# Routed expert lists cut into 32 tiles of 256 rows and 7 of 128, in rings of six, against 30 and 11 in rings of eight

## The chip, the cores and the metric

The kernel runs on one core of one Trainium2 chip. The metric is the device time of one execution in microseconds. Besides the unprofiled runs there is one profiled execution, from which all rows below come.

## The reference, cut to what matters

`x` is 64 batches of 128 tokens with 128 features (8192 tokens), `ctx` is 64 x 77 context rows.

```python
x = x + xattn(ctx, ctx, layernorm(x), Wk, Wv, bv, Wq, bq, Wo, bo)   # one head, softmax over 77 keys
n = layernorm(x)                                                     # 8192 x 128
shared = (gelu(n @ w1s) * (n @ w2s)) @ w3s                           # 128 -> 512 -> 128
idx = argmax(n @ Wg)                                                 # one of 8 experts for each token
for e in range(8):
    y = (gelu(n @ W1[e]) * (n @ W2[e])) @ W3[e]
    final += where(idx == e, y, 0)
out = x + shared + final
```

## The kernel before, in words

**Two stages.** In the first the batches go through attention in 16 groups of four; the shared expert's products are laid between them. Each token's normalised row and its number go by an indirect DMA (line 511) into a list in HBM (`token_rows`), one list for each expert, and x plus the shared expert's part is stored to the output (line 330, `store_base`).

The second stage is the routed one. Each list is filled up to a whole block of 128 rows with padding rows, whose numbers point at dummy rows behind the output (`pad`, line 288: two of the eight pads are issued by ScalarE's queue, six by SP's). All lists together have at most 71 blocks: (8192 + 8 x 127) // 128. The program is fixed before the routing is known, so it always works through 71 blocks: 30 pairs (tiles of 256 rows) and 11 singles (128 rows). Tables `to` (first row of a tile) and `te` (its expert), which VectorE computes from the counts in lines 967 to 1023, say at run time what each tile is. What is not needed runs on spare blocks of padding.

**Order of tiles.** Every fourth tile is a single (`is_single`, `PERIOD = 4`), and so is the last, tile 40. Tile n uses slot n modulo `RING = 8` of the input buffers `row_in` and of the output buffers `row_out`. SP loads tile n + 8 once tile n's scatter has landed (line 376). Before the loop it loads tiles 0 to 7: 0 to 2 as soon as the pairs' table, the pads and the lists are there, tile 3 (a single) only after the singles' table (line 393), and with it all behind it; `store_base(NG - 2)` stands behind tile 7.

**A slot** of the software pipeline, here "slot n", does on TensorE: transpose the rows of tile n + 2 (`fetch_T`, line 1285), the up products of tile n + 1 in two halves, and between and behind these the down product of tile n.

- A pair's up product is 24 matmuls of 256 columns (lines 1299 to 1301: high part, low part and high part again), a pair's down product 8 matmuls of 128 columns (line 1332, each written as two instructions in the trace).
- A single's up product is 6 matmuls of 512 columns with rows and weights exchanged (`s_up`, lines 1312 to 1314). Its result lies the other way round and is turned by 4 transposes (`s_turn`, line 1321), and its down product is 4 matmuls.

VectorE splits the transposed rows in two (`parts`, lines 955 and 957), copies the expert's W3 (line 921, after reading the expert's number into a register), multiplies (`r_inner`, line 927; `s_inner`, line 935; for a single also the copy of the turned result, line 940), and evacuates the down product (`r_out`, line 946). ScalarE copies the expert's W1 and W2 (line 682) and does the Gelu (line 690). GpSimd scatters each 128 rows with an indirect DMA that adds to the output (line 554).

**The loop.** `run_routed` (line 293) writes out slots -1 to `RING + 1`, then loops over whole rings, then writes out the rest: with 41 tiles slots 10 to 33 are three turns of eight slots, and 34 to 40 stand behind. All engines have this loop, each with its own branch.

After the last tile the rest of the shared expert's last group follows, and SP reads the last group's rows back (line 405) when all scatters have landed; VectorE adds (line 1056), SP stores.

Of the kernel before, what the change touches and what calls it, by code (L numbers as in the profile page):

```python
# [23 lines left out]
PAIRS = 30  # L24
# [5 lines left out]
RING = 8  # L30
PERIOD = 4
# [12 lines left out]
SPARE_PAIRS = 2  # L44
SPARES = 2 * SPARE_PAIRS + SINGLES
PADS = E + SPARES
# [39 lines left out]
def xattn_moe(nc, x, ctx_t, keys_in, values_in, w1s, w2s, w3s, W1, W2, W3, out):  # L86
# [4 lines left out]
    with ExitStack() as stack:  # L91
# [45 lines left out]
        left = sb("left", [1, E])  # L137
        left_end = sb("left_end", [1, E])
        left_step = sb("left_step", [1, E])
        iota_t = sb("iota_t", [1, PAIRS])  # L140
        te_f = sb("te_f", [1, PAIRS])
        to_f = sb("to_f", [1, PAIRS])
# [48 lines left out]
        tcmp = xn[0][0:1, 0:PAIRS * E].rearrange("p (c e) -> p c e", e=E)  # L191
        tskip = xn[1][0:1, 0:PAIRS * E].rearrange("p (c e) -> p c e", e=E)
        scmp, sskip = tcmp[:, 0:SINGLES, :], tskip[:, 0:SINGLES, :]

        def pair_entries(table):
            return table[:, :].rearrange("p (c s) -> p c s", s=PERIOD)[:, 0:PAIRS // (PERIOD - 1), 0:PERIOD - 1]

# [89 lines left out]
        def pad(queue, e, row):  # L287
            queue.dma_start(rows[bass.ds(row, P), :], pads[:, e, :]).then_inc(T.padded, 16)
# [19 lines left out]
        def _(sp):  # L308
# [36 lines left out]
            for i in range(NG):  # L345
                if i + 2 < NG:
                    if i >= 1:
                        load_x(i + 2)
                    load_ctx(i + 2)
                for n in halves(i):  # L350
                    if n >= 2:
                        load_half(n)
                if 0 <= i - 4 < IN_LOOP:
                    store_base(i - 4)
                if i == 13:
                    sp.dma_start(w3[:, 0:E * NK * D].rearrange("p (s d) -> p s d", d=D),
                                 W3.rearrange("e (k p) d -> p (e k) d", p=P)).then_inc(T.w3_loaded, 16)
                if i == 14:
                    sp.wait_ge(T.padding_ready, 2)
                    sp.dma_start(out[TOK:TOK + DUMMIES, :].rearrange("(q p) d -> p q d", p=P), pads[:, :, 0:D]  # L360
                                 ).then_inc(T.dummies_zero, 16)
                    sp.dma_start(rows[LIST_ROWS:LIST_ROWS + SPARES * P, :].rearrange("(q p) c -> p q c", p=P),
                                 pads[:, E:PADS, :]).then_inc(T.spares_padded, 16)
# [20 lines left out]
            pairs_first = rows_at(to[0:1, 0:PERIOD - 1], mybir.EngineType.SP, LIST_ROWS + (SPARES - 2) * P)  # L384
# [5 lines left out]
            for k in range(PERIOD - 1):  # L390
                load_tile(tile(0, k), pairs_first[k])
            store_base(NG - 3)
            sp.wait_ge(T.single_tables, 1)
            for k in range(PERIOD - 1, RING):
                load_tile(tile(0, k))
# [7 lines left out]
            for r in range(RING):  # L403
                sp.wait_ge(scattered[r], landed(r, TILES // RING) + (16 if r == (TILES - 1) % RING else 0))
# [12 lines left out]
        def _(pool):  # L417
# [55 lines left out]
            const(nc.gpsimd.iota(iota_t[:, :], [[1, PAIRS]], base=0, channel_multiplier=0,  # L473
# [91 lines left out]
        def _(act):  # L565
# [130 lines left out]
            def slot(t, s):  # L696
                if t_has(s, 2) and s != -1:
                    if s == 1:
# [31 lines left out]
        def _(dve):  # L730
# [231 lines left out]
            def link(ins):  # L962
# [11 lines left out]
            link(nc.vector.tensor_copy(pairs_f[:, :], pair_i[:, :]))  # L974
            inner(NK * (NG - 3) + 3)
# [4 lines left out]
            link(nc.vector.tensor_tensor(tcmp, iota_t[:, :].unsqueeze(2).to_broadcast([1, PAIRS, E]),  # L980
                                         tend[:, :].unsqueeze(1).to_broadcast([1, PAIRS, E]), ALU.is_ge))
            inner(NK * (NG - 2))
            link(nc.vector.tensor_tensor(tskip, tcmp, spare[:, :].unsqueeze(1).to_broadcast([1, PAIRS, E]), ALU.mult))
# [11 lines left out]
            link(nc.vector.tensor_single_scalar(half_i[:, :], cnt_i[:, :], int(np.log2(P)), ALU.arith_shift_right))  # L995
            link(nc.vector.tensor_copy(halves_f[:, :], half_i[:, :]))
            link(nc.vector.tensor_scalar(taken[:, 1:E + 1], tend[:, :], float(PAIRS), None, ALU.min))
            link(nc.vector.tensor_tensor(taken_e[:, 0:E], taken[:, 1:E + 1], taken[:, 0:E], ALU.subtract))
            link(nc.vector.scalar_tensor_tensor(left[:, :], taken_e[:, 0:E], -2.0, halves_f[:, :], ALU.mult, ALU.add))
            link(nc.vector.tensor_tensor_scan(left_end[:, :], first_e, left[:, :], 0.0, ALU.mult, ALU.add))  # L1000
# [59 lines left out]
        def _(pe):  # L1060
# [255 lines left out]
            def s_turn(t):  # L1316
                pe.wait_ge(T.r_inner, 2 * t.n + 1)
                if not (isinstance(t.n, int) and t.n == TILES - 1):
                    pe.wait_ge(T.r_out, 2 * t.n)
                for k in range(NK):  # L1320
                    last = tr(bank[6][:, k * P:(k + 1) * P], gg[t.slot % 2][:, F + k * P:F + (k + 1) * P], ident)
                last.then_inc(T.s_turn_ps, 1)
# [86 lines left out]
```

## Time and profile before

| | us |
|---|---|
| three runs | 440.82, 442.39, 445.37 |
| median | 442.39 |
| the profiled execution | 443.87 |
| its span in the profile | 442.1 |

The span is what the profile shows of the profiled execution; its own time lies 1.8 us above that. Each row of the timeline has a start, a length, the engine, the source line, the operation and its operands (out<-in); in brackets stands how long the engine was idle before it, and for what. PEld is TensorE's weight load, which runs beside its matmuls, SPq is SP's queue of DMAs.

### The profile page before, as it was taken

To read this page: it belongs to the slowest core of one execution; us is meant where nothing else is said; L and a number is where in the kernel's file an instruction comes from. 1 tells how busy PE (TensorE), PEld (TensorE's weight loads), DVE (VectorE), ACT (ScalarE), POOL (GpSimd) and SP (SyncE) were. 2 spreads that over 40 slices of the span, in tenths; PEclk is the share of its full clock that TensorE was granted. 3 is DMA by queue.
4 is the path that set the end of the run, shared out by engine and by line. 5 is a ranking of instruction groups with operands and counts; after the bars stand their busy time and mean duration, and the time that the engine had idled before them with its cause. 6 is when DMAs were issued, how large, how long until landed. Compare 5 with 4: busy or idle time off the path is not lost.

```text
span 442.1 us, 10345 instructions
## 1 busy us (share of the span) xinstructions
PE 423.8 (96%) x3187; PEld 385.9 (87%) x3187; DVE 289.5 (65%) x815; ACT 266.3 (60%) x511; POOL 288.0 (65%) x384
## 2 busy tenths in 40 slices
PE   7887999999999999979998999999999999999997
PEld 6775788888888889869886899999999999999986
DVE  2686677667667676685667756666666666576662
ACT  2547564765566565755662576666766766676641
POOL 6788788667877777787653045656666566566661
PEclk9999999999999999989999999999999999999999
DMA  8123331343133312368922234343344343443232
GB/s 256 55 72 88 86 99 36 87 112 100 33 96 103 112 47 77 99 191 247 162 72 73 76 70 66 45 59 53 54 61 53 45 57 47 54 60 42 26 31 60
DMA packets 52827, 36.07 MB, mean 82 GB/s; under 512 B 4144, under 2 KB 48304, under 8 KB 52784
## 3 DMA queue, kind: packets, MB, share of 16 engines
q1 hardware_dynamic: 39936, 26.11, 22.5%
q0 software_dynamic: 12272, 8.89, 14.7%
q10 hardware_dynamic: 576, 0.55, 0.4%
q8 instruction: 21, 0.34, 0.3%
q14 instruction: 22, 0.18, 0.1%
HBM read 19.16 MB, written 16.36 MB: 80 GB/s over the span
## 4 chain that ended last, share of the span: by engine, by line
PE 76%; POOL 9%; DVE 5%; DMA 4%; issue 3%; SPq 1%; ACT 1%; DVEq 0%; POOLq 0%; ACTq 0%
PE bank L1176 9%; PE bank L1332 8%; PE bank L1299 7%; PE bank L1301 6%; PE bank L1300 6%; PE xy L1332 6%; PE bank L1165 5%; PE bank L1167 4%; PE bank L1166 4%; PE xy L1108 3%; POOL token_rows L511 3%; PE xy L1138 2%; DVE stage L795 2%; PE bank L1117 2%; POOL w L483 2%
## 5 line engine op out<-in xcount | busy, mean ns | idle before, releaser
L554 POOL DMA_INDIRECT y<-row_buf,res x61 | 94.7, 1552 | 61.2 <-DVE row_buf L946 39.9
L682 ACT CAST w_t<-w 128x1024 fp32r x82 | 85.3, 1044 | 9.9 <-issue 6.6
L511 POOL DMA_INDIRECT token_rows<-stage,pos x64 | 63.9, 998 | 25.5 <-issue 16.6
L1299 PE MATMUL bank<-xh,w_t 128*128 128x256 f32 x240 | 72.6, 302 | 0.1
L690 ACT ACTIVATE sge<-bank 128x512 f32<-128x512 f32 x71 | 42.4, 597 | 50.1 <-PE bank L1301 47.9
L1301 PE MATMUL bank<-xh,w_t 128*128 128x256 f32 x240 | 67.5, 281 | 0.0
L1300 PE MATMUL bank<-xl,w_t 128*128 128x256 f32 x240 | 67.3, 281 | 0.0
L607 ACT ACTIVATE sge<-bank 128x512 f32<-128x512 f32 x64 | 38.7, 604 | 43.1 <-PE bank L1167 37.7
L833 DVE TENSOR_TENSOR sg<-sge,bank 128x512 f32<-128x512 f32 x64 | 43.8, 685 | 31.5 <-PE bank L1167 20.9
L927 DVE TENSOR_TENSOR sg<-sge,bank 128x512 f32<-128x512 f32 x60 | 41.2, 686 | 35.1 <-ACT sge L690 35.0
L1176 PE MATMUL bank<-w,sg 128*128 128x128 f32 x480 | 59.8, 278 | 1.5 <-DVE sg L833 1.5
L1176 PEld LDWEIGHTS bank<-w,sg 128*128 128x128 f32 x480 | 57.7, 194 | 3.0 <-DVE sg L833 2.1
L1165 PE MATMUL bank<-parts_s,w 128*128 128x512 f32 x128 | 57.1, 446 | 3.1 <-ACT sge L607 1.7
L1167 PE MATMUL bank<-parts_s,w 128*128 128x512 f32 x128 | 50.4, 394 | 0.0
L1166 PE MATMUL bank<-parts_s,w 128*128 128x512 f32 x128 | 50.2, 392 | 0.0
L1299 PEld LDWEIGHTS bank<-xh,w_t 128*128 128x128 f32 x240 | 45.3, 189 | 0.8 <-DVE sg L935 0.8
L1300 PEld LDWEIGHTS bank<-xl,w_t 128*128 128x128 f32 x240 | 45.6, 190 | 0.0
L1301 PEld LDWEIGHTS bank<-xh,w_t 128*128 128x128 f32 x240 | 45.2, 188 | 0.0
L1332 PE MATMUL bank<-res,sg 128*128 128x128 f32 x328 | 43.4, 275 | 0.1
L1332 PEld LDWEIGHTS bank<-res,sg 128*128 128x128 f32 x328 | 40.7, 191 | 1.6 <-DVE sg L940 0.5
L1165 PEld LDWEIGHTS bank<-parts_s,w 128*128 128x128 f32 x128 | 24.1, 188 | 14.0 <-issue 6.3
L921 DVE COPY res<-w 128x512 f32 x41 | 18.1, 443 | 22.7 <-issue 17.1
(186 smaller groups left out, 872.9 us busy)
## 6 DMA issues: line engine op xcount, KB each, us to landing
res<-x SPq DMA_DIRECT2D x16, 256.0 KB, 4.0
raw<-L_ffn_W SPq DMA_DIRECT2D x16, 256.0 KB, 3.5
y<-res SPq DMA_DIRECT2D x16, 256.0 KB, 3.8
res<-token_rows SPq DMA_DIRECT2D x30, 129.0 KB, 2.3
cxT<-ctx_t SPq DMA_DIRECT2D x16, 154.0 KB, 2.9
y<-padding SPq DMA_DIRECT2D x1, 1472.0 KB, 8.1
token_rows<-stage,pos POOLq DMA_INDIRECT x64, 3.0
y<-row_buf,res POOLq DMA_INDIRECT x61, 3.3
```

The source lines that it names most:

```text
L511: nc.gpsimd.indirect_dma_start(rows, bass.IndirectOffsetOnAxis(ap=pos[g % 4][:, j:j + 1], axis=0), stage[g % STAGES][:, j * ROW:(j + 1) * ...
L554: nc.gpsimd.indirect_dma_start(out, bass.IndirectOffsetOnAxis(ap=row_in[t.slot][:, j, D:ROW].bitcast(I32), axis=0), row_out[t.slot][:, j * ...
L682: nc.scalar.copy(w12_t[t.slot % 2][:, w * 2 * F:(w + 1) * 2 * F], w12[:, bass.ds(e * (4 * F) + w * 2 * F, 2 * F)].bitcast(F32)).then_inc(T ...
L833: nc.vector.tensor_tensor(into[:, k * 512:(k + 1) * 512], sge[n % 2][:, :], shared_banks(n)[1][:, :], ALU.mult).then_inc(T.inner_ready, 1)
L1165: mm(dst, hi, shi[s % 2], start=True, stop=False)
L1166: mm(dst, hi, slo[s % 2], start=False, stop=False)
L1167: mm(dst, lo, shi[s % 2], start=False, stop=True).then_inc(done, 1)
L1176: last = mm(bank[1][:, j * D:(j + 1) * D], sg[g % 2][:, k * 512 + j * P:k * 512 + (j + 1) * P], w3[:, (E * NK + k) * D:(E * NK + k + 1) * ...
L1299: mm(dst, hi, xh[q][:, :], start=True, stop=False)
L1300: mm(dst, hi, xl[q][:, :], start=False, stop=False)
L1301: last = mm(dst, lo, xh[q][:, :], start=False, stop=True)
L1332: last = mm(bank[5 + j][:, 0:D], gg[t.slot % 2][:, k * wide + j * P:k * wide + (j + 1) * P], w3_t[t.slot % 2][:, k * D:(k + 1) * D], start ...
```

## The change

- `PAIRS` is 32, so `SINGLES` is 7 and `TILES` 39. `PERIOD` is 6: five pairs and a single, then again; the last tile, 38, is a single behind two pairs.
- `RING` is 6: input and output buffers for six tiles, SP loads tile n + 6 when tile n's scatter has landed. `run_routed` writes out slots up to 7, loops four turns of six slots (8 to 31), and writes out 32 to 38.
- With 7 singles one case would not fit: all eight lists with an odd number of blocks. VectorE finds it (the odd flags summed, compared with 8) and gives the last expert one more pair; its list is therefore padded by two blocks instead of one, and this pad is one DMA of 256 rows. There is one spare pair more; the zeroed rows are 22 blocks instead of 23.
- The block counts in halves (`half_i`, `halves_f`) are computed earlier, with the pairs; the count of single blocks left over is clipped at zero.
- SP's first loads: tiles 0 to 2, then the store of a base group, tiles 3 and 4 (pairs, which need no singles' table), tile 5 behind the singles' table, then `store_base(NG - 2)`.
- The turning of the last tile waits for the output copy of the tile before, as all the others do.

```diff
-PAIRS = 30
+PAIRS = 32
 SINGLES = (TOK + E * (P - 1)) // P - 2 * PAIRS
...
-RING = 8
-PERIOD = 4
+RING = 6
+PERIOD = 6
+FIRST_LOADS = 3
...
-SPARE_PAIRS = 2
+SPARE_PAIRS = 3
 SPARES = 2 * SPARE_PAIRS + SINGLES
-PADS = E + SPARES
+FIRST_SPARE = E + 1
+PADS = FIRST_SPARE + SPARES
+PAIR_ENTRIES = (PERIOD - 1) * SINGLES
...
-            queue.dma_start(rows[bass.ds(row, P), :], pads[:, e, :]).then_inc(T.padded, 16)
+            if e == E - 1:
+                queue.dma_start(rows[bass.ds(row, 2 * P), :].rearrange("(j p) c -> p j c", j=2), pads[:, e:e + 2, :]
+                                ).then_inc(T.padded, 16)
+            else:
+                queue.dma_start(rows[bass.ds(row, P), :], pads[:, e, :]).then_inc(T.padded, 16)
...
-            for k in range(PERIOD - 1):
+            for k in range(FIRST_LOADS):
                 load_tile(tile(0, k), pairs_first[k])
             store_base(NG - 3)
-            sp.wait_ge(T.single_tables, 1)
-            for k in range(PERIOD - 1, RING):
+            for k in range(FIRST_LOADS, RING):
+                if k == PERIOD - 1:
+                    sp.wait_ge(T.single_tables, 1)
                 load_tile(tile(0, k))
             store_base(NG - 2)
...
             link(nc.vector.tensor_copy(pairs_f[:, :], pair_i[:, :]))
+            link(nc.vector.tensor_single_scalar(half_i[:, :], cnt_i[:, :], int(np.log2(P)), ALU.arith_shift_right))
+            link(nc.vector.tensor_copy(halves_f[:, :], half_i[:, :]))
+            link(nc.vector.scalar_tensor_tensor(left[:, :], pairs_f[:, :], -2.0, halves_f[:, :], ALU.mult, ALU.add))
+            link(nc.vector.tensor_reduce(odd[:, :], left[:, :], AX.X, ALU.add))
+            link(nc.vector.tensor_scalar(odd[:, :], odd[:, :], float(E), None, ALU.is_ge))
+            last_e = pairs_f[:, E - 1:E]
+            link(nc.vector.tensor_tensor(last_e, last_e, odd[:, :], ALU.add))
             inner(NK * (NG - 3) + 3)
...
-            link(nc.vector.tensor_single_scalar(half_i[:, :], cnt_i[:, :], int(np.log2(P)), ALU.arith_shift_right))
-            link(nc.vector.tensor_copy(halves_f[:, :], half_i[:, :]))
...
+            link(nc.vector.tensor_scalar(left[:, :], left[:, :], 0.0, None, ALU.max))
...
             def s_turn(t):
                 pe.wait_ge(T.r_inner, 2 * t.n + 1)
-                if not (isinstance(t.n, int) and t.n == TILES - 1):
-                    pe.wait_ge(T.r_out, 2 * t.n)
+                pe.wait_ge(T.r_out, 2 * t.n)
```

**TensorE at the start of the loop.** Before, the first slot of the loop transposes two blocks and goes on with the up product of a single; `bank` and `xy` are PSUM, `w_t` the expert's weights:

```order
L1332 MATMUL xy<-res,sg 128x128 x4
L296 UNCONDITIONAL_BRANCH
L296 ISA
L1285 MATMUL xy<-identwg,res 128x128 x2
L1350 ISA
L1307 REGISTER_ALU
L1308 ISA
L1312 MATMUL bank<-w_t,xh 128x512
```

In the changed kernel the same place reads:

```order
L1347 MATMUL xy<-res,sg 128x128 x4
L304 UNCONDITIONAL_BRANCH
L304 ISA
L1301 MATMUL xy<-identwg,res 128x128 x2
L1365 ISA
L1307 REGISTER_ALU
L1309 ISA
L1315 MATMUL bank<-xh,w_t 128x256
```

The turn of the loop is moved from the slot with a single's up product to a slot with a pair's; the single's comes two slots later.

**TensorE at the last tile.** Before, the last two tiles are singles (L1312 to L1314 the last one's up product, L1321 the turning, L1165 the shared expert):

```order
L1312 MATMUL bank<-w_t,xh 128x512
L1313 MATMUL bank<-w_t,xh 128x512
L1314 MATMUL bank<-w_t,xl 128x512
L1321 MATMUL xy<-identwg,sg 128x128 x4
L1312 MATMUL bank<-w_t,xh 128x512
L1313 MATMUL bank<-w_t,xh 128x512
L1314 MATMUL bank<-w_t,xl 128x512
L1332 MATMUL bank<-res,sg 128x128 x4
L1321 MATMUL xy<-identwg,sg 128x128 x4
L1165 MATMUL bank<-parts_s,w 128x512
```

Now the last single stands behind a pair:

```order
L1328 MATMUL bank<-w_t,xh 128x512
L1329 MATMUL bank<-w_t,xh 128x512
L1330 MATMUL bank<-w_t,xl 128x512
L1347 MATMUL bank<-res,sg 128x128 x4
L1328 MATMUL bank<-w_t,xh 128x512
L1329 MATMUL bank<-w_t,xh 128x512
L1330 MATMUL bank<-w_t,xl 128x512
L1347 MATMUL xy<-res,sg 128x128 x4
L1336 MATMUL xy<-identwg,sg 128x128 x4
L1181 MATMUL bank<-parts_s,w 128x512
```

Between the two halves of the last up product stands a down product of the pair instead of the turning of a single, and the last turning (L1336) comes right behind the pair's second down product.

**VectorE, the tables.** Before, between two products of the shared expert (L833):

```order
L833 TENSOR_TENSOR sg<-sge,bank 128x512
L972 SCALAR_TENSOR_TENSOR cnt_i<-bank,start_e 1x8
L973 TENSOR_SCALAR pair_i<-cnt_i 1x8
L974 CAST pairs_f<-pair_i 1x8
L833 TENSOR_TENSOR sg<-sge,bank 128x512
```

In the changed kernel, up to the same product (L843):

```order
L983 TENSOR_SCALAR pair_i<-cnt_i 1x8
L984 CAST pairs_f<-pair_i 1x8
L985 TENSOR_SCALAR half_i<-cnt_i 1x8
L986 CAST halves_f<-half_i 1x8
L987 SCALAR_TENSOR_TENSOR left<-pairs_f,halves_f 1x8
L988 TENSOR_REDUCE odd<-left 1x1
L989 TENSOR_SCALAR odd<-odd 1x1
L991 TENSOR_TENSOR pairs_f<-pairs_f,odd 1x1
L843 TENSOR_TENSOR sg<-sge,bank 128x512
```

Six small operations are put ahead of that product, two of them moved up from behind the pairs' table.

## Rows read from the trace of the kernel before

**Rows 1.** The page: the span, and the engines' busy time.

```profile
span 442.1 us, 10345 instructions
PE 423.8 (96%) x3187; PEld 385.9 (87%) x3187; DVE 289.5 (65%) x815; ACT 266.3 (60%) x511; POOL 288.0 (65%) x384
```

**Rows 2.** Busy time by windows: slots 8 to 11, 14, 15, then slots 0 to 38.

```profile
core 0: us, PE busy (x) PEld busy (x) DVE busy (x) ACT busy (x) POOL busy (x), PEclk, DMA share, GB/s
289.38:294.23 4.85, 4.85 (x44) 4.85 (x43) 2.95 (x8) 3.18 (x4) 2.17 (x2) 1.00 0.40 54
294.23:298.98 4.75, 4.75 (x44) 4.75 (x43) 2.70 (x8) 3.17 (x4) 3.08 (x3) 1.00 0.37 47
298.98:302.38 3.40, 3.40 (x26) 3.10 (x25) 2.65 (x7) 3.03 (x4) 2.47 (x2) 1.00 0.33 58
302.38:307.06 4.68, 4.66 (x41) 4.42 (x39) 3.17 (x8) 2.65 (x4) 3.09 (x2) 1.00 0.44 57
316.66:320.06 3.40, 3.40 (x26) 3.13 (x25) 2.84 (x7) 3.11 (x4) 2.55 (x2) 1.00 0.32 58
320.06:324.44 4.38, 4.38 (x40) 4.38 (x39) 2.88 (x8) 2.65 (x4) 3.26 (x2) 1.00 0.44 60
...
254.46:424.84 170.38, 170.32 (x1413) 166.69 (x1411) 110.60 (x263) 117.97 (x147) 103.95 (x67) 1.00 0.38 52
```

**Rows 3.** Waits of TensorE, 256 to 420 us: total, times, longest.

```profile
PEld bank L1299 <- DVE sg L935: 0.8, 3, 0.3
```

**Rows 4.** Timeline of VectorE: a single's product in slots 10 and 14.

```profile
302.06 0.67 DVE L935 TENSOR_TENSOR sg<-sge,bank 128x512 f32<-128x512 f32 x1
...
319.43 0.69 DVE L935 TENSOR_TENSOR sg<-sge,bank 128x512 f32<-128x512 f32 x1
```

**Rows 5.** Timeline of VectorE while it makes the tables.

```profile
238.09 0.69 DVE L833 TENSOR_TENSOR sg<-sge,bank 128x512 f32<-128x512 f32 x1 [1.78 <-PE bank L1167]
...
241.78 0.17 DVE L987 TENSOR_SCALAR to<-to_f 1x30 int32<-1x30 f32 x1
...
243.54 0.15 DVE L995 TENSOR_SCALAR half_i<-cnt_i 1x8 int32<-1x8 int32 x1
...
245.07 0.16 DVE L1004 TENSOR_SCALAR left_step<-left_step 1x8 f32<-1x8 f32 x1
```

**Rows 6.** Waits of SP's queue, 225 to 442 us: the last one before the loads.

```profile
SPq L389 <- DMA token_rows<-padding: 1.3, 1, 1.3
```

**Rows 7.** Timeline of SP's queue and TensorE: the first loads and what follows.

```profile
245.22 1.58 SPq L380 DMA_DIRECT2D res<-token_rows  x3
...
247.58 0.41 PE L1285 MATMUL xy<-identwg,res 128*128 128x128 f32 x2 [0.76 <-DMA res<-token_rows]
```

**Rows 8.** DMA issues, 262 to 420 us: count, size, median us to landing.

```profile
res<-token_rows SPq DMA_DIRECT2D x24, 129.0 KB, 2.3
y<-row_buf,res POOLq DMA_INDIRECT x55, 3.3
res<-token_rows SPq DMA_DIRECT2D x9, 64.5 KB, 1.9
```

**Rows 9.** Timeline of GpSimd and SP: tile 8's last scatter, tile 16's load.

```profile
295.93 1.54 POOL L554 DMA_INDIRECT y<-row_buf,res  x1 [0.77 <-issue]
...
299.34 5.14 SPq L380 DMA_DIRECT2D res<-token_rows  x2
```

**Rows 10.** The scatters (line 554), whole run.

```profile
DMA to landing us min/median/max: 3.2/3.3/4.8
```

**Rows 11.** Timeline of TensorE and VectorE at the last tiles.

```profile
423.24 0.48 PE L1312 MATMUL bank<-w_t,xh 128*128 128x512 f32 x1
...
428.27 0.60 PE L1321 MATMUL xy<-identwg,sg 128*128 128x128 f32 x4
...
424.28 0.69 DVE L935 TENSOR_TENSOR sg<-sge,bank 128x512 f32<-128x512 f32 x1
...
425.12 0.29 DVE L946 COPY row_buf<-xy 128x128 f32<-128x128 f32 x1
```

More of the change, by code:

```diff
@@ L137, in xattn_moe @@
         left = sb("left", [1, E])
+        odd = sb("odd", [1, 1])
         left_end = sb("left_end", [1, E])
         left_step = sb("left_step", [1, E])
-        iota_t = sb("iota_t", [1, PAIRS])
-        te_f = sb("te_f", [1, PAIRS])
-        to_f = sb("to_f", [1, PAIRS])
+        iota_t = sb("iota_t", [1, PAIR_ENTRIES])
+        te_f = sb("te_f", [1, PAIR_ENTRIES])
+        to_f = sb("to_f", [1, PAIR_ENTRIES])
         te = sb("te", [1, ENTRIES], I32)
@@ L190, in xattn_moe @@
         ws_raw = sg[1][:, 0:2 * F]
-        tcmp = xn[0][0:1, 0:PAIRS * E].rearrange("p (c e) -> p c e", e=E)
-        tskip = xn[1][0:1, 0:PAIRS * E].rearrange("p (c e) -> p c e", e=E)
+        tcmp = xn[0][0:1, 0:PAIR_ENTRIES * E].rearrange("p (c e) -> p c e", e=E)
+        tskip = xn[1][0:1, 0:PAIR_ENTRIES * E].rearrange("p (c e) -> p c e", e=E)
         scmp, sskip = tcmp[:, 0:SINGLES, :], tskip[:, 0:SINGLES, :]
         def pair_entries(table):
-            return table[:, :].rearrange("p (c s) -> p c s", s=PERIOD)[:, 0:PAIRS // (PERIOD - 1), 0:PERIOD - 1]
+            return table[:, :].rearrange("p (c s) -> p c s", s=PERIOD)[:, :, 0:PERIOD - 1]
         def single_entries(table):
@@ L362, in _ @@
                     sp.dma_start(rows[LIST_ROWS:LIST_ROWS + SPARES * P, :].rearrange("(q p) c -> p q c", p=P),
-                                 pads[:, E:PADS, :]).then_inc(T.spares_padded, 16)
+                                 pads[:, FIRST_SPARE:PADS, :]).then_inc(T.spares_padded, 16)
             store_base(NG - 4)
@@ L383, in _ @@
             sp.wait_ge(T.pair_rows, 1)
-            pairs_first = rows_at(to[0:1, 0:PERIOD - 1], mybir.EngineType.SP, LIST_ROWS + (SPARES - 2) * P)
+            pairs_first = rows_at(to[0:1, 0:FIRST_LOADS], mybir.EngineType.SP, LIST_ROWS + (SPARES - 2) * P)
             sp.wait_ge(T.spares_padded, 16)
@@ L403, in _ @@
             for r in range(RING):
-                sp.wait_ge(scattered[r], landed(r, TILES // RING) + (16 if r == (TILES - 1) % RING else 0))
+                last = TILES // RING * RING + r
+                sp.wait_ge(scattered[r], landed(r, TILES // RING) + (0 if last >= TILES else 16 if last == TILES - 1 else 32))
             sp.dma_start(b4(y_last), out_v[:, group(NG - 1), :]).then_inc(T.last_read, 16)
@@ L472, in _ @@
             const(nc.gpsimd.memset(taken_e[:, E:E + 1], float(SPARE_PAIRS)))
-            const(nc.gpsimd.iota(iota_t[:, :], [[1, PAIRS]], base=0, channel_multiplier=0,
+            const(nc.gpsimd.iota(iota_t[:, :], [[1, PAIR_ENTRIES]], base=0, channel_multiplier=0,
                                  allow_small_or_imprecise_dtypes=True))
@@ L697, in slot @@
                 if t_has(s, 2) and s != -1:
-                    if s == 1:
+                    if s == PERIOD - 3:
                         act.wait_ge(T.single_tables, 1)
@@ L979, in _ @@
             link(nc.vector.tensor_scalar(spare[:, :], pairs_f[:, :], -1.0, float(PAD_TILES), ALU.mult, ALU.add))
-            link(nc.vector.tensor_tensor(tcmp, iota_t[:, :].unsqueeze(2).to_broadcast([1, PAIRS, E]),
-                                         tend[:, :].unsqueeze(1).to_broadcast([1, PAIRS, E]), ALU.is_ge))
+            link(nc.vector.tensor_tensor(tcmp, iota_t[:, :].unsqueeze(2).to_broadcast([1, PAIR_ENTRIES, E]),
+                                         tend[:, :].unsqueeze(1).to_broadcast([1, PAIR_ENTRIES, E]), ALU.is_ge))
             inner(NK * (NG - 2))
-            link(nc.vector.tensor_tensor(tskip, tcmp, spare[:, :].unsqueeze(1).to_broadcast([1, PAIRS, E]), ALU.mult))
+            link(nc.vector.tensor_tensor(tskip, tcmp, spare[:, :].unsqueeze(1).to_broadcast([1, PAIR_ENTRIES, E]), ALU.mult))
             link(nc.vector.tensor_reduce(to_f[:, :], tskip, AX.X, ALU.add))
```

## The prediction

> **What bounds the kernel now.** I read the page first, then the waits of TensorE, then windows of one slot each, then the timeline at the two ends of the routed stage. On the page the reader is to see that TensorE is busy 96% of the span and the next engine 65% [rows 1]. Busy is modelled, so I don't rest on it: the waits of TensorE between 256 and 420 us have a single row, 0.8 us in three pieces [rows 3]. In the routed stage nothing but TensorE's own instructions sets the time, and its granted clock is 1.00, the upper level (2.4 GHz), in all windows. ScalarE and VectorE are busy some 3.2 and 2.9 us of a slot of 4.85, GpSimd under 3.3 [rows 2].
>
> So the stage can be added up slot by slot [rows 2]. There are four kinds:
> - A, 4.85 us: a pair's up product beside a pair's down product, two blocks transposed;
> - B, 4.75: the same, one block transposed;
> - C, 3.40: a single's up product beside a pair's down product;
> - D, 4.38: a pair's up product beside the turning and down product of a single. Where D follows the first slot of a loop turn it is 4.68.
>
> A ring of four is A + B + C + D = 17.38. Check: slots 0 to 38 are nine of these, then A, B and a C with one block transposed (3.30), 169.32; three late D add 0.8; together 170.1. The window measures 170.38 [rows 2], so the method is 0.26 short over the stage.
>
> **Tiles.** A single costs 17.38 less 3 x 4.85, about 2.8 us; a pair 4.85, or 2.43 a block. The change turns four singles into two pairs: 4 x 2.83 - 2 x 4.85 = 1.6 us gone, all of it on TensorE and so on the path.
>
> **Loop turns.** The three waits are on line 935, VectorE's product of a single [rows 3]. In slot 10, the first of a turn, it starts 3.08 us after the slot's begin (302.06 - 298.98), in slot 14 2.77 us (319.43 - 316.66) [rows 2, 4]. The operations around a loop's begin make VectorE late by 0.3 us, and the next up product waits for just this instruction, with no slack: a D of 4.68 against one of 4.38. After the change turns begin in slots 8, 14, 20 and 26, all with a pair's up product; the single's comes two slots later. There VectorE has 2.9 us of work in 4.85, so 0.3 us is made up. Value taken: 3 x 0.27 = 0.8 us gone, 0 new. Bounds: nothing new, or each of four turns costs 0.3 in its new place, 1.1 us.
>
> The Trainium skill (Advanced Engine Details and Errata, Control Flow Timing) gives a compare-and-branch about 0.11 us, which speaks against four turns instead of three. This trace does not show it on TensorE: slot 10, behind the loop's entry, and slot 14, inside it, both take 3.40 us [rows 2]. By the page the sum would be 0.1 us worse.
>
> **The last tile.** Now the last single stands behind a pair. From the begin of slot 37 its first half and a down product take about 1.6 us (half of C). Counted from the second half's first matmul, VectorE's product starts at +1.04 (424.28 - 423.24), and the copy of the pair's second down product at +1.88, ending at +2.17 [rows 11]. The last turning newly waits for this copy, because both use one bank, and nothing is left to put between: it starts near 1.6 + 2.17 + 0.15 = 3.9 us, where it could at 3.2. Behind it on TensorE stand the shared expert's last products and the end, so these 0.7 us count. They are no loss against before, where two singles in a row wait for each other about as long.
>
> Sum on TensorE, from slot 0 to the last turning. Before 428.27 - 254.46 = 173.81 [rows 2, 11]. After: six rings of 3A + B + C + D = 27.08, so 162.48; slot 36 is a B, 4.75; then 3.9; and the method's 0.26: 171.4. The difference is 2.4 us, the tiles' 1.6 and the turns' 0.8. What follows the last turning is unchanged: the same shared products, then the read of the last rows behind the scatters. GpSimd's scatter of the last tile comes behind that of the pair's second half, which by then has had four microseconds.
>
> **The start.** The first load goes out at 245.22; SP last waited 1.3 us for the pads [rows 6, 7], and TensorE stood idle 0.76 us for this load [rows 7]. Whatever delays the last pad delays everything. The last pad now has two blocks, and it is the last that SP issues. Loads of two blocks land in 2.3 us, of one in 1.9 [rows 8]: 0.4 us later. I take 0.4. Bounds: 0 (the last byte is not what is waited for) and 1.9 (as if a whole transfer stood behind).
>
> By the Trainium skill (DMA: Bandwidth & Descriptors, Anatomy of one DMA) a DMA costs some 2 us whatever its size and its bytes at 436 GB/s, which makes the second block 0.15 us. The rows say 0.4 [rows 8]. By the page the whole would be 0.25 us faster.
>
> **Tables.** Small operations follow each other at 0.19 us (nine from 243.54 to 245.23) [rows 5]. Six more stand ahead of the product at 238.09, which today waits 1.78 us for TensorE [rows 5]: 1.2 us goes in. The three wider operations before the pairs' rows grow with 280 elements instead of 240, together 0.1 to 0.2; the rows are ready at 242.1 instead of 241.95, three microseconds ahead of the first load. Behind, two operations go and one comes. Cost nothing; if the cover were gone, at most 1.2 us, a price I keep for the range only.
>
> **Ring of six.** The chain is: tile n is scattered, the scatter lands, SP loads tile n + 6, slot n + 4 transposes it. For tile 8 the last scatter starts 6.55 us after slot 8 (295.93 - 289.38), lands 3.3 later, tile 16's load goes out at 299.34 and takes 2.3 [rows 2, 8, 9]: 12.3 us from the slot's begin. Four slots in a row of the new order are at least A + B + C + D = 17.4 us. Five are left over. Before it was six slots; nothing waited, and nothing will. At the start `store_base(NG - 2)` no longer stands behind tiles 6 and 7, so the first scatter starts half a microsecond earlier if anything.
>
> **Sum.** -2.4 + 0.4 = -2.0 us. The span goes from 442.1 to 440.1, the profiled execution from 443.87 to 441.9. The median of the three runs, 442.39, lies 1.5 below the profiled execution; the same step from it gives 440.4. That is 0.45%. A measurement of this kernel tells about 1% (4.4 us) from no change, so most likely it shows little.
>
> **Rivals.**
> 1. The loop turns cost in their new place. For it: VectorE is late at each turn's begin, and a pair slot also has a load of the expert's number there. Against: 2 us of idle time in each such slot. Four times 0.27 back: -0.9 us, 441.5.
> 2. The ring of six runs dry: slower. Place: the transposes of slot n + 4. It decides once scatter and load together take over 5 us more than here; the longest landing of a scatter was 4.8 us, the median 3.3 [rows 10], so none came near. Its price would be that four slots take as long as the chain, some 20 us instead of 18.1 on average, 2 us in each of nine stretches: +18 with the gain of 2 off, 458. A ring that is dry only at its first lap would cost 2 to 5 us once: 443 to 445.
> 3. The change doesn't do what it says: a pair in a long row of pairs is dearer than in threes, because ScalarE or GpSimd fall behind over five and catch up in the single's slot. GpSimd scatters twice a slot, 2 x 1.54 = 3.1 us of 4.85 [rows 9]; there is slack in every slot, not only at the single. If it were so the 1.6 us would be gone: 442.
> 4. The pad is free and the last turning stalls less: -3, 439.4.
>
> **Chances.** The forecast 0.58, rival 1 0.18, rival 2 0.06, rival 3 0.10, rival 4 0.08. The range is 437.8 to 443.2: rivals 1, 3 and 4 lie in it, with about 1.5 us on either side for the spread of medians (the runs lie between 440.8 and 445.4); rival 2 is left out. Faster by over 1% (below 438.0) needs rival 4 and a lucky median: 0.07. Slower by over 1% is rival 2: 0.05. Within 1%: 0.88.
>
> **What would show it.** Windows over one ring in the middle should read 27.1 us, the pair slots 4.85, the same at a turn's begin; the waits of TensorE should lose their row on the single's product. TensorE's idle time before the first transposes should be 1.1 to 1.2 us instead of 0.76, the last turning should stand about 0.7 us behind the end of the pair's last down product. The forecast is wrong if TensorE waits for a load of `row_in` in the routed stage, if a pair slot takes over 4.9, or if the first load goes out later than 246.

## The result, and the profile after

| | before | changed |
|---|---|---|
| median, us | 442.44 (4 runs, 440.82 to 445.37) | 437.24 (4 runs, 437.16 to 437.81) |
| ratio, 95% interval | | 0.988 (0.984 to 0.992) |
| the profiled execution, its span | 443.87, 442.1 | 437.24, 435.4 |

The forecast was 440.4, with a range that ended at 437.8. The change is faster by 5.2 us, where 2.0 were forecast. Two later measurements, described below, put it at 3.3 and 3.7 us, at 0.992 of before both times. So two questions stand: why about 3.6 and not 2.0, and why the first set showed 5.2. The ratios leave out executions over 1.5% above the fastest of their kernel, of which there are two, both in the changed kernel's second measurement and one of them the profiled one.

The head of the page of the changed kernel, beside [rows 1]:

```profile
span 435.4 us, 10320 instructions
## 1 busy us (share of the span) xinstructions
PE 417.9 (96%) x3195; PEld 381.8 (88%) x3195; DVE 285.7 (66%) x810; ACT 263.0 (60%) x507; POOL 288.3 (66%) x384
```

The share of TensorE is the same 96%: it is still the engine that sets the time, and it is busy 5.9 us less. How these are spread over the span the page doesn't say. For that, one ring in the middle of the routed stage and the whole stage, by windows, beside [rows 2]: slots 12, 13 and 14 are pairs with two blocks transposed (12 begins directly behind the single's slot), 15 a pair with one, 16 the single's up product, 17 the single's down product.

```profile
core 0: us, PE busy (x) PEld busy (x) DVE busy (x) ACT busy (x) POOL busy (x), PEclk, DMA share, GB/s
305.58:310.41 4.83, 4.83 (x45) 4.83 (x44) 2.94 (x8) 3.19 (x4) 2.07 (x2) 1.00 0.42 57
310.41:315.21 4.80, 4.80 (x44) 4.80 (x43) 2.92 (x8) 3.18 (x4) 3.08 (x3) 1.00 0.34 41
315.21:320.02 4.81, 4.81 (x45) 4.81 (x43) 3.06 (x8) 3.19 (x4) 2.57 (x2) 1.00 0.37 55
320.02:324.72 4.70, 4.70 (x44) 4.70 (x42) 2.67 (x8) 3.18 (x4) 3.60 (x3) 1.00 0.33 44
324.72:328.11 3.39, 3.39 (x26) 3.13 (x25) 2.83 (x7) 3.02 (x4) 2.61 (x2) 1.00 0.50 75
328.11:332.48 4.37, 4.37 (x41) 4.37 (x40) 2.89 (x8) 2.75 (x4) 3.22 (x2) 1.00 0.46 61
251.67:421.83 170.16, 169.69 (x1439) 167.50 (x1438) 108.92 (x258) 115.34 (x144) 106.10 (x69) 1.00 0.38 52
```

And the same stretch, slot 0 to the last turning, before the change:

```profile
254.46:428.27 173.81, 173.64 (x1431) 169.18 (x1430) 112.86 (x267) 118.57 (x148) 106.77 (x69) 1.00 0.39 52
```

The reader is to see that the stage shrank by 3.65 us (forecast 2.4), and that the ring takes 26.90 us where the forecast wrote 27.08. Every pair slot is 0.02 to 0.05 shorter than its counterpart before, the clock being 1.00 in both. Nothing in the diff touches what a pair slot does.

The two executions differ at two more places. TensorE's first transposes of the routed stage stand at 244.82, against 247.58 [rows 7]: 2.76 us earlier, ahead of everything that was forecast. From the last turning to the end it is 13.57 against 13.83. Together 3.65 + 2.76 + 0.26 = 6.67, and with the 0.03 between the first transposes and slot 0 the whole difference of the spans, 6.7. The 13.83 is that execution's own: in two further traces of kernels that share this end it is 13.51 and 13.48, so nothing changed there.

The waits of TensorE in the routed stage (250 to 425 us) are two views. Its weight load:

```profile
PEld xy L1336 <- DVE sg L945: 0.6, 1, 0.6
PEld bank L1347 <- DVE sg L937: 0.3, 1, 0.3
```

and its matmuls:

```profile
PE xy L1336 <- DVE row_buf L956: 0.5, 1, 0.5
```

The row on a single's product at the turns [rows 3] is gone, and no row names a load of `row_in`. What is left are the last turning and, in slot 37, the weight load of the last pair's down product, once each.

### The profile page after: what moved, and what is told of

Read it like the earlier page. It is cut to its first block, busy times and chain, and to the rows that moved or that the text cites. A ratio compares the mean times of both kernels' runs of the same rounds, so it can differ in the third digit from the quotient of the medians.

```text
span 435.4 us, 10320 instructions
## 1 busy us (share of the span) xinstructions
PE 417.9 (96%) x3195; PEld 381.8 (88%) x3195; DVE 285.7 (66%) x810; ACT 263.0 (60%) x507; POOL 288.3 (66%) x384
## 4 chain that ended last, share of the span: by engine, by line
PE 74%; POOL 10%; DMA 6%; DVE 4%; issue 3%; SPq 1%; ACT 1%; POOLq 0%; DVEq 0%; ACTq 0%
PE bank L1192 9%; PE bank L1347 8%; PE bank L1315 7%; PE bank L1316 7%; PE bank L1317 7%; PE xy L1347 7%; PE bank L1181 5%; PE bank L1183 4%; PE bank L1182 4%; PE xy L1124 2%; PE xy L1154 2%; PE bank L1133 2%; DMA raw<-L_ffn_W 2%; POOL row_buf L466 2%; DVE stage L805 2%
## 5 line engine op out<-in xcount | busy, mean ns | idle before, releaser
L564 POOL DMA_INDIRECT y<-row_buf,res x65 | 101.1, 1555 | 64.9 <-DVE row_buf L956 39.0
L692 ACT CAST w_t<-w 128x1024 fp32r x78 | 81.6, 1047 | 10.7 <-issue 7.8
L1315 PE MATMUL bank<-xh,w_t 128*128 128x256 f32 x256 | 77.1, 301 | 0.0
L1316 PE MATMUL bank<-xl,w_t 128*128 128x256 f32 x256 | 71.5, 279 | 0.0
L1317 PE MATMUL bank<-xh,w_t 128*128 128x256 f32 x256 | 71.4, 279 | 0.0
L937 DVE TENSOR_TENSOR sg<-sge,bank 128x512 f32<-128x512 f32 x64 | 43.9, 686 | 37.9 <-ACT sge L700 37.8
L843 DVE TENSOR_TENSOR sg<-sge,bank 128x512 f32<-128x512 f32 x64 | 43.8, 685 | 30.1 <-PE bank L1183 20.7
L1182 PE MATMUL bank<-parts_s,w 128*128 128x512 f32 x128 | 50.2, 392 | 0.0
L1315 PEld LDWEIGHTS bank<-xh,w_t 128*128 128x128 f32 x256 | 48.3, 189 | 0.0
L1316 PEld LDWEIGHTS bank<-xl,w_t 128*128 128x128 f32 x256 | 48.3, 189 | 0.0
L1317 PEld LDWEIGHTS bank<-xh,w_t 128*128 128x128 f32 x256 | 48.1, 188 | 0.0
L1347 PE MATMUL bank<-res,sg 128*128 128x128 f32 x312 | 41.2, 275 | 0.0
L1347 PEld LDWEIGHTS bank<-res,sg 128*128 128x128 f32 x312 | 38.5, 191 | 0.9 <-DVE sg L937 0.3
L1347 PE MATMUL xy<-res,sg 128*128 128x128 f32 x256 | 33.7, 274 | 0.0
```

Of the source, the lines that this page charges most:

```text
L564: nc.gpsimd.indirect_dma_start(out, bass.IndirectOffsetOnAxis(ap=row_in[t.slot][:, j, D:ROW].bitcast(I32), axis=0), row_out[t.slot][:, j * ...
L692: nc.scalar.copy(w12_t[t.slot % 2][:, w * 2 * F:(w + 1) * 2 * F], w12[:, bass.ds(e * (4 * F) + w * 2 * F, 2 * F)].bitcast(F32)).then_inc(T ...
L937: nc.vector.tensor_tensor(gg[t.slot % 2][:, half * F:(half + 1) * F], ge[half][:, :], bank[UP_BANKS[half][1]][:, :], ALU.mult).then_inc(T. ...
L1182: mm(dst, hi, slo[s % 2], start=False, stop=False)
L1315: mm(dst, hi, xh[q][:, :], start=True, stop=False)
L1316: mm(dst, hi, xl[q][:, :], start=False, stop=False)
```

## The experiments

Each kernel was also run with a profile, and in each trace three lengths were read from the timeline of TensorE: when the routed stage's first transposes begin, from slot 0 to the last turning ("the stage"), and, where it says something, the rest. A median of ten runs settles about 1.5 us here, a stage in a trace less than 0.1, as the first two experiments show.

**1. Both kernels again.** No edit.

> The kernel before, unchanged, for a second trace. The profile of before that the prediction rests on shows its first transposes of the routed stage at 247.58 us, the changed kernel's at 244.82. Theory A (most of this 2.8 us is one execution differing from another, in the arrival of the first loads and in a clock that fell near 195 us): this trace shows the first transposes at 244.5 to 246.5, pair slots of 4.85 and a stage of 173.8 from slot 0 to the last turning. Theory B (the change itself moved it): 247 to 248 again. If the pair slot reads 4.81 here too, the slot's 0.04 us is also a matter of the execution; if it reads 4.85, it belongs to the change.

> The changed kernel, unchanged, for a second trace and an interval. Both theories: ratio 0.987 to 0.991; pair slots 4.81, the stage from slot 0 to the last turning 170.2. Theory A lets the first transposes vary by a microsecond or more between executions, theory B holds them at 244.8.

Before: 442.89 (10 runs), ratio to the other runs of before 1.001 (0.997 to 1.005). Changed: 439.81 (10 runs), 0.992 (0.988 to 0.995), where 0.987 to 0.991 had been expected. A third measurement of the changed kernel followed with the last batch:

> The changed kernel, unchanged, in more rounds. From the parts as measured so far (tiles 1.8, loop turns 0.85, place of the weights 1.0, pads -0.2, a shorter zeroing 0.1): 3.6 us below before, ratio 0.992. If the first comparison was the truer one: 0.988.

439.99 (9 runs) against 443.68, 0.992 (0.988 to 0.995). The first set of four, all between 437.16 and 437.81, was a lucky one: the other runs lie between 437.35 and 444.53. The mean granted clock that is on record for each execution says where the luck lay. It was 1.000 in three of the first four executions of the changed kernel, but in only three of the nineteen later ones, and in 22 of 74 of the kernel before. Executions at 1.000 alone have a median of 437.3 us (6 of the changed kernel) and 441.1 (22 of before), 3.8 apart; at 0.992 it is 439.8 (8) and 442.9 (21), 3.1 apart. The clocks of before in the first set aren't on record, but its times, 440.82 to 445.37, are those of a mixture. So that set compared a mixture with executions of the changed kernel that were mostly at 1.000.

The traces, with those of the other experiments (the runs on record in batches come from three chips, and the changed kernel's stage is the same on all three):

| kernel | first transposes | stage |
|---|---|---|
| before; again | 247.58; 248.22 | 173.81; 173.72 |
| changed; again; third | 244.82; 252.45; 248.16 | 170.16; 170.15; 170.12 |
| before, loop from slot 9 | 247.43 | 172.91 |
| before, W1/W2 384 bytes down | 246.43 | 172.85 |
| before, ring of four | 245.87 | 251.34 |
| changed, W1/W2 384 bytes up | 246.06 | 171.07 |
| before, padding zeroed in pieces | 244.35 | 173.76 |
| changed, padding zeroed in pieces | 243.98 | 170.12 |
| the same, W1/W2 384 bytes down | 244.03 | 170.99 |
| the same, W1/W2 128 bytes up | 244.14 | 170.98 |

(The 252.45 is of the execution of 444.53 us, the longest of the changed kernel; only its stage is read.) The stage repeats within 0.1 us, so its 3.65 are the change's. The first transposes move by over 3 us from execution to execution of one kernel (244.82 and 248.16), so the 2.76 of the first pair are not. Theory A was right in this, but the trace of before did not come out as it said: 248.22, where it had expected 244.5 to 246.5.

**2. The loop turns.** In the kernel before, the loop starts one slot earlier, so that a turn begins with slot 9 and the single's product stands behind its first slot. This should take the wait of [rows 3] away and nothing else.

```
-        first = RING + 2
+        first = RING + 1
```

> The kernel before with its loop begun one slot earlier, so that turns begin in slots 9, 17 and 25 with a pair's up product and the single's comes one slot later. The forecast's step on loop turns: the three waits on the single's product go, the stage from slot 0 to the last turning falls by 0.8 us to 173.0. Rival: each turn costs the same in its new place, the stage stays at 173.8.

The stage took 172.91 us, 0.85 less than the mean of the two traces of before (173.77). Three windows: slot 12, the D slot 15, which before took 4.38, and the stage.

```profile
306.60:311.46 4.86, 4.86 (x45) 4.86 (x44) 2.94 (x8) 3.18 (x4) 2.10 (x2) 1.00 0.40 57
319.61:323.99 4.38, 4.38 (x40) 4.38 (x39) 2.88 (x8) 2.65 (x4) 3.26 (x2) 1.00 0.48 61
254.31:427.22 172.91, 172.79 (x1431) 169.13 (x1430) 113.33 (x267) 119.10 (x148) 107.28 (x69) 1.00 0.39 52
```

The six D slots inside the loop were 4.38 or 4.39, those next to a turn too, and the wait's row was gone. (The three outside the loop take 4.44 or 4.45, as before.) The pair slots kept their price (4.86 here). The median, 442.43 (0.999, 0.995 to 1.002), can't show so little. The term "three late D, 0.8" is right, and it is separate from the shorter pair slots.

**3. The place of a buffer.** What else could shorten a pair slot? The diff changes the sizes of several small buffers (the padding is 516 bytes a partition shorter, the tables a little longer), and every buffer allocated behind them moves. The copies of W1 and W2, `w_t` in the rows, which a pair's up product reads as the stationary operand and a single's as the moving one, begin at byte 194,912 of each partition instead of 195,296 (this follows from the order and sizes of the allocations in the kernel). They are the last buffer allocated, so 384 bytes put in front of them in the changed kernel move them alone, to where they lay before:

```
+        shift = sb("shift", [P, 96])
```

> The changed kernel with an unused 384 bytes ahead of the two buffers that hold the expert's W1 and W2, so that they lie where they lay before (byte 195296 of a partition instead of 194912). Theory (the pair slot's 4.81 us instead of 4.85 comes from where these buffers lie, a side effect of smaller tables and one block of padding less): pair slots back at 4.85, the stage from slot 0 to the last turning at 171.2 to 171.4 instead of 170.2. Rival (it comes from the ring of six or the order of tiles): 4.81 and 170.2 stay.

```profile
307.22:312.07 4.85, 4.85 (x44) 4.85 (x43) 2.95 (x8) 3.18 (x4) 2.08 (x2) 1.00 0.41 57
312.07:316.89 4.82, 4.82 (x44) 4.82 (x43) 2.93 (x8) 3.18 (x4) 3.08 (x3) 1.00 0.35 41
321.71:326.45 4.74, 4.74 (x43) 4.74 (x42) 2.69 (x8) 3.18 (x4) 3.65 (x3) 1.00 0.32 45
252.94:424.01 171.07, 170.59 (x1440) 168.32 (x1438) 109.02 (x258) 115.20 (x144) 106.21 (x69) 1.00 0.38 51
```

The stage is 171.07, 0.9 more than the changed kernel's and 0.1 under what was expected, and the windows (slots 12, 13, 15, the stage) have 4.85, 4.82 and 4.74 where it had 4.83, 4.80 and 4.70. The same from the other side, the kernel before with `te` and `to` allocated elsewhere, which moves its W1 and W2 down by 384 bytes:

```
-        te = sb("te", [1, ENTRIES], I32)
-        to = sb("to", [1, ENTRIES], I32)
...
+            te = eb("te", [1, ENTRIES], I32)
+            to = eb("to", [1, ENTRIES], I32)
```

> The kernel before with its two tile tables (384 bytes) laid elsewhere, so that the buffers of W1 and W2 lie at byte 194912, as in the changed kernel. Theory: pair slots 4.81 instead of 4.85, the stage 172.6 to 172.8 instead of 173.8. Rival: 4.85 and 173.8 stay.

```profile
305.65:310.48 4.83, 4.83 (x44) 4.83 (x43) 2.94 (x8) 3.19 (x4) 2.06 (x2) 1.00 0.40 59
310.48:315.18 4.70, 4.70 (x43) 4.70 (x42) 2.68 (x8) 3.19 (x4) 3.09 (x3) 1.00 0.33 42
318.58:322.94 4.36, 4.36 (x40) 4.36 (x39) 2.87 (x8) 2.65 (x4) 3.25 (x2) 1.00 0.44 60
253.35:426.20 172.85, 172.61 (x1432) 168.27 (x1430) 112.86 (x267) 118.74 (x148) 106.76 (x69) 1.00 0.38 52
```

4.83 and 4.70 in the old kernel too (slots 12, 13, 15, the stage), and 0.9 us less in all. The medians, 439.97 (0.996, 0.993 to 0.999) and 442.64 (1.000, 0.997 to 1.004), are too coarse for this; taken alone, the second would even speak against it. The traces decide, because the slots move one by one and in both kernels alike, and because the 0.9 us are nine times what the stage's length varies from trace to trace.

Is it "lower is faster"? Two more places, both on the kernel of experiment 6 below, one execution each:

> The kernel of e7 with its tile tables laid elsewhere, so that the W1/W2 buffers lie another 384 bytes lower, at byte 194528. Theory (the exact position decides, by which neighbours are read at once): the pair slot is at one of the two levels, 4.81 or 4.85, and the stage between 170.1 and 171.4. Rival (lower is faster, in proportion): pair slots of 4.77, the stage at 169.2.

> The kernel of e7 with the W1/W2 buffers 128 bytes higher, at byte 195040. Theory (exact position): one of the two levels, 170.1 or 171.1. Rival (in proportion to the shift): a third of the way, 170.4.

At byte 194,528 the stage was 170.99, at 195,040 it was 170.98:

```profile
250.99:421.97 170.98, 170.50 (x1439) 168.23 (x1438) 108.97 (x258) 115.21 (x144) 106.18 (x69) 1.00 0.38 51
```

Both are the slow level, so it isn't monotonic: of 194,528, 194,912, 195,040 and 195,296 only 194,912 is fast. Two of these kernels, the one with 384 bytes and the one with 128 bytes put in front, move nothing but the W1/W2 buffers; where the two tables are laid elsewhere, the attention stage's buffers and the tables move too. So it is the place of W1/W2 that matters. By what rule stays open. Modulo 256 the fast place is 96 and the three slow ones are all 224, which is a thing to try next and, from four places, no rule. What is shown is two levels 0.9 us apart, reached from both kernels.

**4. The ring.** The theory of rival 2 was that a ring runs dry when the chain from a slot's begin to its row in the ring (12.3 us) and what hangs on it outlast the slots that it has for it. Six buffers can't show this, four can:

```
-RING = 8
+RING = 4
```

> The kernel before with a ring of four instead of eight, the order of tiles unchanged; it measures when a ring runs dry. The forecast's chain (scatter, landing, load: 12.3 us from a slot's begin, wanted two slots later) is then longer than two slots (7.8 to 9.6 us): the stage becomes 20 times about 12.4 us, some 250 us instead of 173.8, and TensorE waits for loads in every other slot. If the chain is overrated, the stage stays below 200 us, and the ring of six had more than five microseconds left.

519.9 us (one run). The stage took 251.3 us. Its waits (250 to 505 us):

```profile
PEld xy L1285 <- DMA res<-token_rows: 52.9, 19, 3.7
PE xy L1285 <- DMA res<-token_rows: 49.3, 19, 3.5
```

Weight load and matmul stand in the same 19 stalls, for the load that tile n + 4 needs, some 50 us in all and none over 3.7. The windows give the rest:

```profile
252.77:504.11 251.34, 201.18 (x1431) 189.97 (x1430) 116.63 (x267) 118.99 (x148) 106.90 (x69) 0.90 0.26 36
```

TensorE is idle for 251.34 - 201.18 = 50.2 us, and busy 27.5 us longer than before the edit (201.18 against 173.64) with the same number of matmuls, at a granted clock of 0.90 instead of 1.00. Together these are the stage's 77.5 us more. The expectation, 20 times 12.4 us, gave 250. The rival's mechanism exists, with its own row; in the changed kernel that row is absent. The load with the least time to spare there, tile 32's, landed at 382.03 and its transposes began at 386.28: with six buffers 4.2 us were left over, where five were forecast.

**5. What moves the first transposes.** In the first pair of traces 0.9 us of the 2.76 are there before group 13 of the attention stage (the transposes of a group's normalised rows ahead of it stand at 180.70 and 179.80). Most of the rest, 1.9 us, arises in group 13 and right behind it. GpSimd zeroes the padding there, and VectorE normalises four tiles. VectorE and GpSimd before:

```profile
193.81 2.56 POOL L501 MEMSET padding<- 128x2967 f32 x1
193.87 3.15 DVE L795 TENSOR_SCALAR stage<-res,st,rs 128x128 f32<-128x128 f32 x4 [0.59 <-POOL rs L491]
...
196.60 1.04 PE L1147 MATMUL xy<-identwg,stage 128*128 128x128 f32 x4 [2.62 <-DVE stage L795]
```

and after the change:

```profile
192.57 2.45 POOL L511 MEMSET padding<- 128x2838 f32 x1
192.64 3.05 DVE L805 TENSOR_SCALAR stage<-res,st,rs 128x128 f32<-128x128 f32 x4 [0.24 <-POOL rs L501]
...
195.26 0.81 PE L1163 MATMUL xy<-identwg,stage 128*128 128x128 f32 x4 [2.16 <-DVE stage L805]
```

The four operations begin 0.06 us behind the zeroing and take 3.1 us in both; TensorE waits for them over 2 us. The change shortens the zeroing by 0.11 us and no more. What follows the stall differs more. From these transposes to the next group's it is the same work; here are before and the third trace of the changed kernel:

```profile
196.60:210.91 14.31, 14.31 (x96) 13.00 (x97) 8.23 (x29) 7.89 (x17) 10.93 (x19) 0.88 0.92 261
196.22:210.65 14.43, 14.43 (x96) 13.08 (x97) 8.22 (x29) 7.77 (x17) 10.91 (x19) 0.88 0.90 256
```

and here the first trace of the changed kernel and the kernel before with a ring of four:

```profile
195.26:208.07 12.81, 12.81 (x97) 11.54 (x97) 8.19 (x29) 7.74 (x17) 10.71 (x19) 1.00 1.01 286
196.40:209.30 12.90, 12.86 (x97) 11.61 (x98) 8.27 (x29) 7.77 (x17) 10.80 (x19) 1.00 1.01 284
```

Behind the stall part of the stretch ran at the lower of TensorE's two levels in some executions (granted clock 0.88, 1.5 us more) and none of it in others. Of the eight traces with the zeroing in one piece, the 252.45 left out, five have the 0.88 and three the 1.00, and either kernel is on both sides. So 1.5 us of the 2.76 are this, and 0.4 the longer wait.

If the zeroing holds VectorE, it should be moved away. In the kernel before it was cut into five pieces, laid in groups 5 to 9:

```
+            def clear_pads(q, n=5):
+                w = PADS * ROW
+                lo, hi = q * w // n, (q + 1) * w // n
+                nc.gpsimd.memset(padding[:, lo:hi], 0.0).then_inc(T.padding_ready, 1)
...
-                nc.gpsimd.memset(padding[:, :], 0.0).then_inc(T.padding_ready, 1)
-                pool.wait_ge(T.padding_ready, 1)
+                pool.wait_ge(T.padding_ready, 5)
...
+                if 5 <= i < 10:
+                    clear_pads(i - 5)
```

> The kernel before with GpSimd's zeroing of the padding (2.56 us in one piece, in attention group 13) cut into five pieces of half a microsecond in groups 5 to 9. Theory A: while GpSimd zeroes, VectorE's four normalising operations take 3.15 us instead of 1.1, TensorE waits 2.6 us for them and its granted clock falls; with the pieces elsewhere that wait goes to 0.3 or less, the clock stays, and the time falls by 2 to 3.5 us (ratio 0.992 to 0.995), more than the block less to zero in the change can give (0.1 us). Rival: the wait comes from the DMAs in flight there (the load of W3); then it stays and the ratio is 1.000.

```profile
194.23 1.12 DVE L801 TENSOR_SCALAR stage<-res,st,rs 128x128 f32<-128x128 f32 x4 [0.20 <-POOL rs L491]
```

1.12 us instead of 3.15 for the same four operations, and TensorE no longer waits for them. In none of the four traces with the pieces did the clock fall behind this place. 440.69 us (10 runs, 439.33 to 443.03), 0.9945 (0.9915 to 0.9975): an improvement of 2.4 us that has nothing to do with the change. The rival, the load of W3, would have left the wait in place. The Trainium skill states the reason (SBUF — State Buffer, Who interferes with whom): a `tensor_scalar` can take the port pair that VectorE shares with GpSimd, and whoever has it first blocks the other until it is done. The traces agree. The first of the four operations alone, before:

```profile
193.87 2.58 DVE L795 TENSOR_SCALAR stage<-res,st,rs 128x128 f32<-128x128 f32 x1 [0.59 <-POOL rs L491]
```

It ends at 196.45, 0.08 us behind the end of the zeroing (193.81 + 2.56 = 196.37), and takes 2.58 us where it takes 0.36 with the pieces; in all nine traces with the zeroing in one piece it ends 0.08 or 0.09 behind. The other three are done 0.57 us later, at 197.02; the second had begun at 194.13, which is why the whole is 0.5 us less than 2.56 + 1.12.

**6. The two together.** The changed kernel with the padding zeroed in pieces.

> The changed kernel with the zeroing of the padding in five pieces, as in e3. If the two effects are independent: the attention stage loses its wait of 2.2 us or more, the routed stage stays at 170.2, and the time is 2 to 3 us below the changed kernel (ratio to before 0.984 to 0.987). Rival: a wait on something else takes its place, and it equals the changed kernel.

436.01 us (4 runs, 435.61 to 436.45), 0.988 (0.984 to 0.991) of before; span 434.4. Its stage is 170.12, like the changed kernel's, and its first transposes stand at 243.98; in four traces of kernels with the pieces these lie between 243.98 and 244.35, in the eight others (without the 252.45) between 244.82 and 248.22. It is the fastest kernel of this study. Its lead over the changed kernel, 3.8 us by the later medians (of different sets, one of them of four runs; 2 to 3 were expected), comes from before the routed stage alone, and much of it is a smaller spread: all four executions have a granted clock of 0.999 or 1.000. Against the changed kernel's six executions at 1.000 (437.3) the lead is 1.3 us. With four runs this is a tendency.

## Why the prediction was wrong in its size

The direction and the main mechanism held; faster by over 1% had been given 7 in 100, and the first measurement says it. Step by step:

- **What bounds the kernel**: right. TensorE's own instructions set the time of the stage before and after.
- **Tiles, -1.6, with slots that "keep their price"**: this is the step that failed, in the line "six rings of 3A + B + C + D = 27.08". A ring in the middle measured 26.90, and the stage 170.16 against the forecast's 171.4: 1.2 us less. The first reason is the place of the W1/W2 buffers, which the forecast left out altogether: 0.9 us over the stage, shown in both directions. The second is small: A was read at 4.85 only from slots behind a single's slot. At the old place (experiment 3) a pair slot behind another pair slot took 4.82 in the last four rings, two in each, and 4.85 or 4.86 in the first two rings: 8 x 0.03 = 0.24 us. That, and 0.1 of the method's 0.26 that didn't come back (it is mostly D slots outside the loop, 4.44 each, three before and two now), make up the 0.33 between 171.4 and 171.07. Why these slots are shorter, and not in the first rings, stays open. With 3.65 = 0.85 (turns) + 0.9 (place) + the rest, 1.9 us are left for the tiles, against 1.6 forecast.
- **Loop turns, -0.8, new places free**: right, 0.85 by experiment 2. In slot 8, 14, 20 and 26 no wait appeared. The 0.11 us that the Trainium skill (Advanced Engine Details and Errata, Control Flow Timing) gives a compare-and-branch didn't show on TensorE either: slot 14, where a turn begins, takes 4.81, and so does slot 2, its counterpart outside the loop.
- **The last turning, 3.9 us behind slot 37's begin**: right, 3.99 (417.84 to 421.83). It did wait for the copy from the shared bank, 0.5 us:

```profile
419.52 0.48 PE L1328 MATMUL bank<-w_t,xh 128*128 128x512 f32 x1
420.56 0.69 DVE L945 TENSOR_TENSOR sg<-sge,bank 128x512 f32<-128x512 f32 x1 [0.46 <-PE bank L1330]
421.39 0.29 DVE L956 COPY row_buf<-xy 128x128 f32<-128x128 f32 x1
421.83 0.63 PE L1336 MATMUL xy<-identwg,sg 128*128 128x128 f32 x4 [0.47 <-DVE row_buf L956]
```

VectorE's product starts 1.04 behind the second half's first matmul (420.56 - 419.52), its copy 1.87 behind, where [rows 11] gave 1.04 and 1.88. Two durations read from before carried over to the hundredth.

- **The pad, +0.4**: of the right kind, its size not settled. From the first pad's issue to the first load it took 6.51 to 6.95 us in the six traces with one block in the last pad (mean 6.67) and 6.62 to 7.33 in the seven with two (mean 6.95): +0.28. TensorE's idle time before the first transposes says the same, 0.63 to 1.24 us (mean 0.86) and 0.81 to 1.59 (mean 1.13); the first changed trace, with 0.81, lay under the 1.1 to 1.2 that was to be the sign. The estimate by the Trainium skill was 0.15 (DMA: Bandwidth & Descriptors, Anatomy of one DMA, a section on DMAs that GpSimd issues, while SP issues this pad), that by [rows 8] 0.4. The measured 0.28 lies between, and with this scatter it excludes neither.
- **Tables, 0**: right. The product that was to take up the six operations (1.78 us of waiting in [rows 5]) still waits for TensorE:

```profile
235.29 0.69 DVE L843 TENSOR_TENSOR sg<-sge,bank 128x512 f32<-128x512 f32 x1 [0.40 <-PE bank L1183]
...
239.11 0.18 DVE L1004 TENSOR_SCALAR to<-to_f 1x35 int32<-1x35 f32 x1
```

The pairs' rows are there at 239.3, the first load went out at 242.54, after SP had waited 1.1 us for the pads (before 1.3 [rows 6]).

- **Ring of six**: right, the chain was never the last, with 4.2 us to spare instead of five; experiment 4 shows what it looks like when it is.
- **The sum**: the parts now give -3.65 + 0.28 = -3.4, and the second and third measurements (-3.3 and -3.7) agree. Their times, 439.8 and 440.0, lie in the range given and near the forecast, but that flatters it: before had medians of 443.14 and 443.68 in these sets, where the forecast started from 442.39. The rest of the first measurement's 5.2 is the spread of a set of four, three of them at a granted clock of 1.000; in the traces this spread lies before the routed stage, and 1.5 us of it in the stretch behind the zeroing.
- **Rivals**: 1 and 3 would have made the stage longer than 171.4 and fall with it. Rival 4 (the pad free and a shorter stall, -3) gave the nearest time for a wrong reason: the stall was there.

The range failed at the low end twice over: the stage gave 1.2 us more than its sum, and only about 1.5 us were allowed for the spread of a median. Four runs in a row stood together 2.7 us under the later medians of the same kernel.

## What to carry to other kernels

Add up a stage that one engine fills slot by slot, but take each kind of slot behind each kind of neighbour that it will have, and check where the buffers lie in both kernels: a size changed in one place moves those allocated behind it, and matmuls may run half a per cent faster or slower for it. Judge effects of about one microsecond by the length of a stage in two or three traces and not by medians, and split the span first, since a stretch that the change doesn't touch can differ by as much as the change gives. Compare executions with the same granted clock where there are enough. When a short GpSimd operation stands beside a VectorE one that takes three times as long as elsewhere, move it.

## What the runs showed of the hardware that was not expected

- Where the W1/W2 operand lies in a partition changed how fast matmuls ran back to back: pair slots of 4.83 and 4.70 us at byte 194,912, of 4.85 and 4.74 or 4.75 at 195,296, at a granted clock of 1.00 and with no wait in either; 0.9 us over the stage. Of four places only one was fast. The rule behind it is open.
- A zeroing of 2.5 us on GpSimd made four VectorE operations of 1.12 us together take 3.1, and TensorE wait over 2 us for them. The first of the four ended 0.08 or 0.09 us behind the zeroing in all nine traces that have it in one piece. Such a stall was followed by a stretch partly at the lower clock level in five traces (0.88 over 14.4 us), and by none in three (1.00 over 12.8).
- With a ring of four buffers the granted clock fell to 0.90 over the stage, behind 19 waits of up to 3.7 us; the matmuls' 27.5 us more were over a third of the whole loss.
